# Table offsets read as final element offsets, without a range check in registers

## The diff under test

The tables now hold final offsets: window number times 128 for the window tables, tile number times 128 for the table of slot rows. The multiplication by 128 in the engines' registers is gone, in every place where a table is read. The load no longer emits the check of each value against its bounds; this also holds for the first edges that SyncE reads in the score stage. On VectorE one small operation of the first stage falls away, and for each of the eight parts of the scatter stage a shift is replaced by a multiplication.

```diff
-        pool.iota(wval[:, 2:3], pattern=[[0, 1]], base=0, channel_multiplier=1, **f).then_inc(s_pool, 1)
+        pool.iota(wval[:, 2:3], pattern=[[0, 1]], base=0, channel_multiplier=P, **f).then_inc(s_pool, 1)
...
-        link(nc.vector.tensor_scalar(lead[:, :], tval[:, :, 2], float(P), None, ALU.mult))
-        link(nc.vector.tensor_tensor(target[:, :, :], target[:, :, :], over_edges(lead[:, :]), ALU.subtract))
+        link(nc.vector.tensor_tensor(target[:, :, :], target[:, :, :], over_edges(tval[:, :, 2]), ALU.subtract))
...
-def windows(nc, engine, table, tile, n, max_val=W - 1):
-
-    _, w = nc.values_load_multi_w_load_instructions(table[0:1, bass.ds(tile, n)], engines=(engine,),
-                                                    min_val=0, max_val=max_val)
+def offsets(nc, engine, table, first, n, max_val=(W - 1) * P):
+
+
+    _, w = nc.values_load_multi_w_load_instructions(
+        table[0:1, bass.ds(first, n)], engines=(engine,), min_val=0, max_val=max_val,
+        skip_runtime_bounds_check_because="the tables are made on the chip, and clamped there")
     return w
...
-                w = windows(nc, mybir.EngineType.DVE, t["window"], x.at() * G, G)
+                w = offsets(nc, mybir.EngineType.DVE, t["window"], x.at() * G, G)
...
-                    into = t["nodes_b"][:, bass.ds(w[j] * P, P)]
+                    into = t["nodes_b"][:, bass.ds(w[j], P)]
...
-                _, first = nc.values_load_multi_w_load_instructions(
-                    t["first_edge"][0:1, bass.ds(x.at() * G, G)], engines=(mybir.EngineType.SP,), min_val=0,
-                    max_val=E - P)
+                first = offsets(nc, mybir.EngineType.SP, t["first_edge"], x.at() * G, G, E - P)
...
-                                            values[:, bass.ds(w[j] * P, P)], start=True, stop=True)
+                                            values[:, bass.ds(w[j], P)], start=True, stop=True)
...
-                    r = windows(nc, mybir.EngineType.SP, pair_row, y * SET, SET, K - 1)
+                    r = offsets(nc, mybir.EngineType.SP, pair_row, y * SET, SET, (K - 1) * P)
                     for j in range(SET):
-                        sp.dma_start(rows[q][:, j, :], d["slots"][bass.ds(r[j] * P, P), :]).then_inc(s_rows[q], 16)
+                        sp.dma_start(rows[q][:, j, :], d["slots"][bass.ds(r[j], P), :]).then_inc(s_rows[q], 16)
...
-                    into = sums[j % 2][:, bass.ds(w[j] * P, P)]
+                    into = sums[j % 2][:, bass.ds(w[j], P)]
```

More of the change, by code:

```diff
@@ L1155, in group @@
                 h = x.slot(0, 2)
-                w = windows(nc, mybir.EngineType.PE, t["window"], x.at() * G, G)
+                w = offsets(nc, mybir.EngineType.PE, t["window"], x.at() * G, G)
                 pe.wait_ge(s_node, x.at() + 1)
@@ L1162, in group @@
                     last = nc.tensor.matmul(ps_k[h][:, j * D:(j + 1) * D], of_node[h][:, j * P:(j + 1) * P],
-                                            t["nodes_a"][:, bass.ds(w[j] * P, P)], start=True, stop=True)
+                                            t["nodes_a"][:, bass.ds(w[j], P)], start=True, stop=True)
                 last.then_inc(s_k, 1)
@@ L1580, in pairs @@
                                              ALU.add))
-                link(nc.vector.tensor_scalar(pair_row[:, here], pair_first[:, :], TP - 1.0, float(a * TP), ALU.min,
+                link(nc.vector.tensor_scalar(pair_first[:, :], pair_first[:, :], TP - 1.0, float(a * TP), ALU.min,
                                              ALU.add))
-                link(nc.vector.tensor_scalar(pair_window[:, here], pair_off[0:1, here], 0.0, None, ALU.max))
-                nc.vector.tensor_scalar(pair_window[:, here], pair_window[:, here], 7, None,
-                                        ALU.arith_shift_right).then_inc(s_pair, 1)
+                link(nc.vector.tensor_scalar(pair_row[:, here], pair_first[:, :], float(P), None, ALU.mult))
+                nc.vector.tensor_scalar(pair_window[:, here], pair_off[0:1, here], 0.0, None, ALU.max)\
+                    .then_inc(s_pair, 1)
             a = x.at() - CLEAR
@@ L1636, in group @@
                 h = x.slot(-1, 2)
-                w = windows(nc, mybir.EngineType.DVE, pair_window, (x.at(-1) - FIRST) * SET, SET)
+                w = offsets(nc, mybir.EngineType.DVE, pair_window, (x.at(-1) - FIRST) * SET, SET)
                 v.wait_ge(s_sum, x.at(-1) + (1 + SLOTS - FIRST))
```

## The program it belongs to

```python
def _rgcn_layer(x, W, SW, b, src, dst, rel):
    xt = jnp.einsum('nd,rde->rne', x, W)
    msg = xt[rel, src]
    agg = jax.ops.segment_sum(msg, dst, num_segments=x.shape[0])
    return jax.nn.relu(agg + x @ SW + b)

# attention, 8 heads of 16
scores = jnp.einsum('ehd,ehd->eh', q[src], k[tgt]) / np.sqrt(HD)
scores = scores + (curv @ Wc + bc)
smax = jax.ops.segment_max(scores, tgt, num_segments=num_nodes)
p = jnp.exp(scores - smax[tgt])
probs = p / jax.ops.segment_sum(p, tgt, num_segments=num_nodes)[tgt]
messages = (probs[:, :, None] * v[tgt]).reshape(scores.shape[0], -1)
out = jnp.zeros_like(x).at[src].add(messages)
```

## Where the time went without the edit

| | us |
|---|---|
| median of 3 runs | 10277.73 |
| lowest, highest | 10266.56, 10343.19 |
| the profiled execution | 10302.84 |
| its span | 10301.0 |

### Its profile

The page is one execution under the profiler, slowest core; times in us unless marked ns, Lnnn a source line. Parts: engine busy times, 40 slices in busy tenths (PEclk is TensorE's granted clock), DMA queues, the critical chain, the costliest instruction groups (busy, mean ns, idle before and its releaser), DMA issues. The chain is left out here.

```text
span 10301.0 us, 193245 instructions
## 1 busy us (share of the span) xinstructions
PE 6601.6 (64%) x28252; PEld 5806.5 (56%) x28253; DVE 6477.0 (63%) x17073; ACT 2798.3 (27%) x6953; POOL 6603.7 (64%) x6718
## 2 busy tenths in 40 slices
PE   0444444444777776777388888888347777777746
PEld 0233333333466666666288888888246666666644
DVE  5254444444567776676488888888635666666645
ACT  0100000000322222222155555555233333333201
POOL 1177777776477777777077777777376666666600
PEclk9755555555655555555655555555556666666657
DMA  1722222222322222222255555555235555555521
GB/s 37 204 62 62 62 62 62 62 62 58 139 58 60 61 60 56 60 61 57 63 139 136 136 136 136 136 136 137 56 96 133 135 134 135 134 134 135 130 66 31
DMA packets 1093422, 984.29 MB, mean 96 GB/s; under 512 B 224876, under 2 KB 970796, under 8 KB 1093243
## 3 DMA queue, kind: packets, MB, share of 16 engines
q0 software_dynamic: 214240, 442.60, 16.0%
q1 hardware_dynamic: 699363, 407.53, 14.9%
q10 hardware_dynamic: 179712, 133.04, 6.5%
HBM read 791.54 MB, written 210.74 MB: 97 GB/s over the span
## 5 line engine op out<-in xcount | busy, mean ns | idle before, releaser
L652 POOL DMA_INDIRECT stage_msg<-xt,stage_index x3328 | 3282.7, 986 | 1399.4 <-issue 1038.4
L674 PE MATMUL stage_ps_agg<-stage_hot,stage_msg 128*128 128x128 f32 x6656 | 1714.7, 439 | 1922.8 <-DMA stage_msg<-xt,stage_index 1711.5
L674 PEld LDWEIGHTS stage_ps_agg<-stage_hot,stage_msg 128*128 128x128 f32 x6656 | 1481.6, 328 | 2069.5 <-DMA stage_msg<-xt,stage_index 962.7
L1475 POOL DMA_INDIRECT slots<-big,stage_index x1664 | 1679.6, 1009 | 733.2 <-issue 452.1
L1087 POOL DMA_INDIRECT big<-q,stage_index x1664 | 1597.4, 960 | 755.4 <-issue 444.1
L747 DVE TENSOR_TENSOR big<-big,stage_ps_agg 128x128 f32 x3328 | 957.3, 288 | 1495.2 <-PE stage_ps_agg L674 1091.7
L1529 PE MATMUL stage_ps_sums<-stage_hot,big 128*128 128x128 f32 x4160 | 959.4, 412 | 283.4 <-DVE big L1647 275.4
L1519 PE MATMUL stage_ps_val<-nodes_a,big 128*128 x3328 | 762.7, 401 | 486.8 <-issue 476.1
L1529 PEld LDWEIGHTS stage_ps_sums<-stage_hot,big 128*128 128x128 f32 x4160 | 863.9, 311 | 373.2 <-DVE big L1647 316.5
L1647 DVE TENSOR_TENSOR big<-big,stage_ps_sums 128x128 f32 x2080 | 493.2, 286 | 833.3 <-issue 803.4
L1519 PEld LDWEIGHTS stage_ps_val<-nodes_a,big 128*128 128x128 f32 x3328 | 652.8, 292 | 537.1 <-issue 537.1
(11 more groups left out here) (254 smaller groups left out, 8523.5 us busy)
## 6 DMA issues: line engine op xcount, KB each, us to landing
big<-slots SPq DMA_DIRECT2D x2080, 66.0 KB
stage_trow<-targets ACTq DMA_DIRECT2D x832, 128.0 KB
big<-in_edge_attr_dram SPq DMA_DIRECT2D x1664, 64.0 KB
xt<-big SPq DMA_DIRECT2D x26, 2048.0 KB, 6.6
stage_msg<-xt,stage_index POOLq DMA_INDIRECT x3328
stage_lanes<-buckets SPq DMA_DIRECT2D x832, 49.0 KB
big<-q,stage_index POOLq DMA_INDIRECT x1664
slots<-big,stage_index POOLq DMA_INDIRECT x1664
```

The source lines that it names most:

```text
L652: pool.indirect_dma_start(msg[q][:, j, :], None, xt, bass.IndirectOffsetOnAxis(ap=index[q][:, j:j + 1], axis=0))\
L674: last = nc.tensor.matmul(ps[q % 2][:, j, :], msg[q][:, j, :], hot[q % 2][:, j, :], start=True, stop=True)
L1475: pool.indirect_dma_start(d["slots"], bass.IndirectOffsetOnAxis(ap=index[q][:, j:j + 1], axis=0), total[q][:, j, :], None).then_inc(s_sc[q ...
```

## Measured

Faster: a run takes 2.9% less time than it did.

| | before | after |
|---|---|---|
| median of 4 runs, us | 10291.54 | 9997.98 |
| lowest, highest | 10266.56, 10343.19 | 9965.26, 10026.02 |
| span of the profiled execution | 10301.0 | 10024.0 |
| instructions in the trace | 193245 | 168284 |

The ratio of after to before is 0.9708, 95% interval 0.9675 to 0.9741: 2.9% faster.

What follows compares the result with a forecast made beforehand. It took GpSimd's row transfers to pace most stages and VectorE the scatter stage until GpSimd takes over. About 195 us there plus some 35 in the drain made 230; 10,278 less 230 gave 10,050 us, range 9,960 to 10,170.

Steps and rivals of the forecast that it cites:

- VectorE has no slack in the scatter stage: Scatter stage: VectorE's other work leaves no slack, so it sets the pace, 5.81 us per group.
- its gap of 2.02 us per group: Scatter stage, VectorE ahead of five additions: 521.4 us over 258 groups, reading windows with range check and multiplication by 128.
- GpSimd takes over at 5.23 us per group: Scatter stage: a cut above 0.58 us per group leaves GpSimd's four transfers setting the pace at 5.23 us.
- about 195 us: Scatter stage: saving from 360 groups times 0.55 us once GpSimd sets the pace.
- half of the gap, 1 us: Scatter stage, VectorE: range check and multiplication by 128 estimated at about half the gap, 1 us per group.
- a cut of 0.7 us over 56 sets gives some 35 us: Drain behind the scatter, sets taking 5.1 us each: cheaper table reads save some 35 us more.
- I expect nothing: Second aggregation and score stage: GpSimd alone sets the pace, other engines' reads are hidden, so no gain.
- The way to the other side: Scatter stage: gap nearly all register load, VectorE keeps its pace, kernel about 10,280 us; within 1% given 0.10.

## Looking back

### Why the prediction was right, and where a term was wrong

The main cause: each value that an engine loaded into a register was followed by a range check of 0.26 to 0.28 us on that engine's sequencer, and in the scatter stage two sequencers stood on the path, one after the other. The stage has two parts here: the middle, from the first addition of VectorE to the last scatter of GpSimd, and the drain, from there to the last addition. In the middle, 2,083 us before and 1,886 after, VectorE set the pace, and its five checks per set of five tiles cost it 1.4 us; with the check put back on VectorE alone, 175 of the 197 us of the middle were gone, and with it taken out on VectorE alone the middle took 1,882 us, as in the full change (1,886). In the drain SyncE sets the pace; with the check put back on SyncE alone the drain took 281 us, against 209 after the change and 284 before.

Point by point:

- The prediction said that VectorE has no slack in the scatter stage, that its gap of 2.02 us per group is the reading of the windows, and that GpSimd takes over at 5.23 us per group. That held in all three parts: 5.23 us per group was measured, and the middle became 197 us shorter, where the prediction had "about 195 us". It had worked out 0.58 us per group and then multiplied 360 by 0.55 without a reason; 0.58 would have given 209 us. The length of the middle over 360 groups fell from 5.79 to 5.24 us each, so 0.55 was the better figure, by luck as far as the text shows. This term did not depend on the size of the check, since GpSimd's pace caps it: the cut had only to be above 0.58 us.
- It took the check and the multiplication for half of the gap, 1 us. The five checks alone are 1.4 us, and the gap fell by 1.55 us, to 0.47. What stays is the load, whose 1.2 us in three sets of four are partly hidden behind the operation of 0.83 us that runs ahead of it.
- The drain was the mis-sized term: "a cut of 0.7 us over 56 sets gives some 35 us" (the product is 39), against 75 measured. The step that failed is whose time was counted. The prediction listed VectorE's gap and the wait for landing rows side by side (47.4 us, of which 44.2 were for the rows) and gave no working for the 0.7 us. The instructions of SyncE in the drain follow each other without a wait, with at most 0.13 us between two: before the change three sets in four took it 5.18 us each (a load of 1.07, five checks of 0.26, five transfers issued at 0.52 us each, and the loop), after it 3.83 us. All of the 1.35 us per set was on the path, and 56 times 1.35 is 76 us. VectorE's check in that stretch was the second limit: put back alone it made the drain 235 us, and on top of SyncE's it made no difference (281 us with it, 283 without).
- "I expect nothing", of the second aggregation and the score stage, was nearly right. In the trace the score stage is 10 us shorter in every kernel without its checks (2,092 to 2,093 us, against 2,101 to 2,103 in the four with them), and the first aggregation 2 to 6 us; of the second the runs can't tell, as it varies by more from one execution to the next. In the score stage GpSimd still waits for nobody in the steady state. Its transfers became slightly quicker: 960 ns each before, 954 after, and 1,664 times 6 ns is 10 us; in the other six kernels they took 959 to 960 ns with the checks there and 953 without. The first two lines below are GpSimd and TensorE in the kernel before, the next two after. Whether TensorE's or SyncE's checks there slowed the transfers, and how, was not tried.

```profile
L1087 POOL DMA_INDIRECT big<-q,stage_index x1664 | 1597.4, 960 | 755.4 <-issue 444.1 <-ACT stage_index L1119 311.2
...
L1162 PE MATMUL stage_ps_key<-nodes_a,big 128*128 x3328 | 796.4, 415 | 19.9 <-issue 18.0 <-ACT big L1107 0.8
```

```profile
L1086 POOL DMA_INDIRECT big<-q,stage_index x1664 | 1587.3, 954 | 756.7 <-issue 488.4 <-ACT stage_index L1118 268.3
...
L1161 PE MATMUL stage_ps_key<-nodes_a,big 128*128 x3328 | 794.9, 414 | 0.0
```

- The multiplication by 128, which the prediction did not separate, is small: with all checks back the middle was 14 us shorter than before, and VectorE took 50 ns less per set from the end of its load to its fifth addition, which is 18 us over 360 sets. The register instruction ahead of each addition took 69 ns before and 57 without the multiplication.
- The way to the other side, a gap made almost wholly of the load with little of it the check, did not happen. The load stayed about as long as it was (a median of 1,191 ns before and 1,218 after), and the gap fell all the same.

The terms add up to 272 us in the profiled executions where the prediction had 230, and the time came to 9,998 us where it had 10,050; 40 of the 42 us between them are the drain.

A rival was TensorE: its busy time fell from 6,602 to 6,317 us and its matmuls in the scatter stage from 396 to 349 ns, which looks like a cause. The clock in that stretch, before and then after (busy us of each engine with counts, the granted clock, the DMA share, GB/s):

```profile
8000.00:9500.00 1500.00, 1102.10 (x4907) 968.44 (x4908) 908.77 (x2839) 480.97 (x1291) 1038.92 (x1033) 0.61 0.57 134
```

```profile
8000.00:9500.00 1500.00, 1003.96 (x5452) 891.03 (x5452) 1018.28 (x3154) 500.40 (x1435) 1150.13 (x1148) 0.77 0.63 149
```

The mean granted clock rose from 0.61 to 0.77 of 2.4 GHz, so more of the stretch ran at the upper of the two levels, 1.2 and 2.4 GHz. I read it as a follower of the pace: TensorE got 11% more matmuls in the same time. With the check back on VectorE and out on TensorE the clock was 0.67 and VectorE waited ahead of its additions for nothing but its own issue; and putting 1.14 us of checks per group back on TensorE cost nothing. Nor did the middle follow the clock among the kernels with VectorE's check out: 1,873 us at 0.74, 1,882 at 0.73 and 1,886 at 0.77. The clock by itself was not held fixed in any run, so how much slack it gives TensorE is open.

### What to carry to other kernels

Register instructions are work that no busy share shows: look for idle time put down to "issue" ahead of a line with a computed address, count the values that it loads, and price each check at 0.26 to 0.28 us on its engine. Then ask, stage by stage and also for the run-out behind a stage, whose sequencer is on the path: taking out the check was worth 175 to 187 us on VectorE (check put back alone, and taken out alone), 72 on SyncE and nothing on TensorE. Where another engine takes over, the gain ends at its pace, and here a floor worked out from that engine's rows forecast it well (195 us as predicted, 209 with the unrounded pace, 197 measured).

### What the runs showed of the hardware that was not expected

The load of five registers has two durations. In the scatter stage after the change every fourth set took VectorE 0.60 us and the three others 1.22 to 1.25 (medians); on SyncE it was 0.52 against 1.11 to 1.15. Four values took 0.33 us on TensorE. Five words a set start at a multiple of 16 bytes in every fourth set only, if the table does, and that fits the pattern; the cause was not tried. The 1.07 us load is over a quarter of SyncE's 3.83 us per set in the drain. The Trainium skill, page "DMA: Bandwidth & Descriptors", section "Latency and other measured facts", gives about 600 ns as the floor of such a load; here the load of four values took a median of 333 ns on TensorE and 343 on VectorE, so the measurement decides: such a load can be shorter than that.

The register operation of the same check took 183 ns on VectorE and 147 on SyncE, a ratio of 1.24. The Trainium skill, page "Advanced Engine Details and Errata", section "Clock Domains", has the sequencer of VectorE at 0.96 GHz and those of the other engines at 1.2 GHz; the trace agrees, as 1.2 over 0.96 is 1.25.

The second aggregation varies from one execution to the next: 2,169 to 2,207 us in the four kernels whose instructions are the same up to its end, and up to 2,294 us in all eight profiled executions, with the mean transfer of GpSimd between 2,900 and 4,700 us from 995 to 1,078 ns. The two lines are of the shortest (the check back on SyncE in the scatter stage alone) and the longest (the check out on VectorE in the scatter stage alone):

```profile
L651 POOL DMA_INDIRECT stage_msg<-xt,stage_index x1385 | 1377.8, 995 | 422.1 <-issue 351.1 <-ACT stage_index L620 71.0
```

```profile
L651 POOL DMA_INDIRECT stage_msg<-xt,stage_index x1302 | 1404.2, 1078 | 396.7 <-issue 372.0 <-ACT stage_index L620 24.7
```

The two longest had the check on VectorE in the aggregations, but so had the kernel before with 2,199 us and the one with the checks back in the other stages only with 2,209, so the check is not shown to be the cause. The two longest were also taken on another chip than the four kernels with the check back on one engine of the scatter stage, or in the other stages only; that may be the reason and was not tried. This is why the lengths of single stages were read here, and not only the totals.
